# Patch stage of a vision tower: softmax with the keys on partitions, the maxima subtracted by a product

### Which function is being tuned?

```python
h = einsum('bnf,df->bnd', patches(x), W) + b          # patch embedding
n = layernorm(h)
q, k, v = n @ Wq, n @ Wk, n @ Wv                      # 16 heads, 4 key/value groups, 16 wide
q, k = rope(q), rope(k)
p = softmax(einsum('bhqd,bhkd->bhqk', q, k) / sqrt(256))
h = h + einsum('bhqk,bhkd->bhqd', p, v) @ Wo
x = layernorm(h)
```

### What does the change do?

TensorE computes the scores of a tile twice. The first time they are as before, and VectorE only takes their maxima, into a table that is transposed and copied. The second time the operands are exchanged, so that the keys are on partitions, and a product of a table of 0 and -1 with the transposed maxima is added into the same PSUM. ScalarE takes the exponential straight from there. v and a block of ones are the stationary operands of the product with the probabilities; the result already has features on partitions, and no transpose of probabilities or attention follows. The sums arrive broadcast over the features, and are inverted by ScalarE (logarithm and exponential) and one Newton step on VectorE, which gives the negative inverse; the residual subtracts. The copy of k under a mask goes from VectorE to ScalarE. The rotary embedding's last addition, in the patch stage and in the layer stage, is one instruction with a reversed operand where it was two.

```diff
             def scores(n, s):
...
-                wait_for(pe, pt_ready, 2 * n)
+                wait_for(pe, exp_done, 2 * n)
...
-            def transpose_probs(n, s, rl):
-                wait_for(pe, exp_done, 2 * n + rl + 1)
-                for t in range(2 * rl, 2 * rl + 2):
-                    for img in range(2):
-                        cols = slice(img * P, (img + 1) * P)
-                        mm = pe.transpose(sc[:, t, cols], probs[:, s, t, cols], identity[:, :])
-                mm.then_inc(pt_done, 1)
+            def transpose_peaks(n, s):
+                wait_for(pe, peaks_ready, 2 * (n + 1))
+                pe.transpose(sc[:, 0, 2 * P:3 * P], top[:, s].rearrange("p t x -> p (t x)"), identity[:, :]).then_inc(peaks_turned, 1)
+
+            def shifted_scores(n, s):
+                wait_for(pe, peaks_kept, n + 1)
+                for img in range(2):
+                    cols = slice((2 + img) * P, (3 + img) * P)
+                    for t in range(4):
+                        rows = slice(32 * t, 32 * t + 32)
+                        pe.matmul(sc[:, t, cols], k_diag[rows, s, img].rearrange("p g k -> p (g k)"),
+                                  qT[rows, s, img].rearrange("p a q -> p (a q)"), start=True, stop=False)
+                    for t in range(4):
+                        rows = slice(32 * t, 32 * t + 32)
+                        mm = pe.matmul(sc[:, t, cols], shift[rows, img], topT[rows, s], start=False, stop=True)
+                        if img == 1 and t % 2 == 1:
+                            mm.then_inc(shifted_done, 1)
 
             def mix(n, s):
-                wait_for(pe, pt_ready, 2 * (n + 1))
+                wait_for(pe, exp_done, 2 * (n + 1))
...
-                for pair in range(8):
-                    img, t = pair // 4, pair % 4
-                    at = pair * 2 * (HD + 1)
-                    mm = pe.matmul(ao[:, at:at + 2 * (HD + 1)], probsT[:, s, t, img * P:(img + 1) * P],
-                                   v_diag[:, s, img, t % 2].rearrange("p g d -> p (g d)"), start=True, stop=True)
+                for img in range(2):
+                    for t in range(4):
+                        cols = slice(img * P, (img + 1) * P)
+                        pe.matmul(ao[32 * t:32 * t + 32, cols], v_diag[:, s, img, t % 2], probs[:, s, t, cols], start=True, stop=True)
+                for t in range(4):
+                    mm = pe.matmul(ao[32 * t:32 * t + 32, 2 * P:4 * P], ones[:, :], probs[:, s, t], start=True, stop=True)
                 mm.then_inc(pv_done, 1)
-
-            def transpose_attn(n, s):
...
             def step(t, i, s, has, late):       # TensorE
                 if has(3):
                     scores(t - 3, 1 - s)
+                if has(1):
+                    transpose_x(t - 1, 1 - s)
                 if has(0):
                     embed(t, s, i)
-                if has(1):
-                    transpose_x(t - 1, 1 - s)
-                if has(4):
-                    transpose_attn(t - 4, s)
                 if has(3):
-                    transpose_probs(t - 3, 1 - s, 0)
+                    transpose_peaks(t - 3, 1 - s)
+                if has(2):
+                    transpose_qk(t - 2, s)
                 if has(1):
                     project(t - 1, 1 - s)
                 if has(3):
-                    transpose_probs(t - 3, 1 - s, 1)
-                if has(2):
-                    transpose_qk(t - 2, s)
+                    shifted_scores(t - 3, 1 - s)
                 if has(4):
                     output(t - 4, s)
                 if has(3):
...
+            def spread_k(n, s):                 # ScalarE, was VectorE
+                half = GROUPS * HD
+                for rl in range(2):
+                    for par in range(2):
+                        ins = nc.scalar.activation(k_diag[rl * half:(rl + 1) * half, s, :, par],
+                                                   xq[0:half, 2 * P:3 * P].rearrange("p (g k) -> p g k", g=2),
+                                                   ACT.Copy, scale=k_mask[0:half, par:par + 1])
+                ins.then_inc(kd_ready, 1)
+
+            def keep_peaks(n, s):
+                wait_for(act, peaks_turned, n + 1)
+                wait_for(act, shifted_done, 2 * (n - 1))
+                nc.scalar.copy(topT[:, s], sc[:, 0, 2 * P:3 * P]).then_inc(peaks_kept, 1)
+
+            def exponent(n, s):
                 wait_for(act, pv_done, n - 1)
+                for rl in range(2):
+                    wait_for(act, shifted_done, 2 * n + rl + 1)
+                    nc.scalar.activation(probs[:, s, 2 * rl:2 * rl + 2], sc[:, 2 * rl:2 * rl + 2, 2 * P:4 * P], ACT.Exp,
+                                         scale=scale).then_inc(exp_done, 1)
+
+            def invert(n, s):
+                wait_for(act, pv_done, n + 1)
+                nc.scalar.activation(log_den[:], ao[:, 2 * P:4 * P], ACT.Ln).then_inc(inv_steps, 1)
+                wait_for(act, inv_steps, 2 * n + 1)
+                wait_for(act, norm_steps, after(n, 2 * (n - 1) + 2))
+                nc.scalar.activation(near_inv[:], log_den[:], ACT.Exp, scale=-1.0).then_inc(inv_steps, 1)
...
             def step(t, i, s, has, late):       # ScalarE
                 if has(2):
                     spread_v(t - 2, s)
-                if has(3):
-                    exponent(t - 3, 1 - s, 0)
+                if has(4):
+                    invert(t - 4, s)
                 if has(1):
                     keep_xT(t - 1, 1 - s)
                 if has(3):
-                    exponent(t - 3, 1 - s, 1)
-                if has(4):
-                    keep_aT(t - 4, s)
-                if has(3):
-                    keep_probsT(t - 3, 1 - s, 0)
-                    keep_probsT(t - 3, 1 - s, 1)
+                    keep_peaks(t - 3, 1 - s)
                 if has(2):
                     keep_qT(t - 2, s)
+                    spread_k(t - 2, s)
+                if has(3):
+                    exponent(t - 3, 1 - s)
...
-                for e in range(2):
-                    nc.vector.tensor_tensor(qk[:, s, :, e], by_cos[:, :, e], by_sin[:, :, 1 - e], ALU.add).then_inc(rope_steps, 1)
+                nc.vector.tensor_tensor(qk[:, s], by_cos[:], by_sin[:, :, ::-1], ALU.add).then_inc(rope_steps, 2)
...
-            def soften(n, s):
...
+            def peaks(n, s):
+                wait_for(dve, peaks_turned, n - 1)
                 for rl in range(2):
                     wait_for(dve, scores_done, 2 * n + rl + 1)
...
+                    nc.vector.tensor_reduce(top[:, s, 2 * rl:2 * rl + 2, 0:4],
+                                            sc[:, 2 * rl:2 * rl + 2, 0:2 * P].rearrange("p t (c k) -> p t c k", k=SEQ),
+                                            AX.X, ALU.max).then_inc(peaks_ready, 1)
 
             def divide(n, s):
...
+                wait_for(dve, inv_steps, 2 * (n + 1))
+                nc.vector.tensor_tensor(close[:], ao[:, 2 * P:4 * P], near_inv[:], ALU.mult).then_inc(norm_steps, 1)
                 wait_for(dve, norm_steps, 2 * n + 1)
...
+                wait_for(dve, at_ready, n)
+                nc.vector.scalar_tensor_tensor(minus_inv[:], close[:], 2.0, near_inv[:], ALU.subtract, ALU.mult).then_inc(norm_steps, 1)
+                wait_for(dve, norm_steps, 2 * n + 2)
+                wait_for(dve, y_done, n - 1)
+                nc.vector.tensor_tensor(aT[:, s].rearrange("p a g q -> p g a q"), ao[:, 0:2 * P].rearrange("p (g a q) -> p g a q", g=2, a=2),
+                                        minus_inv[:].rearrange("p (g a q) -> p g a q", g=2, a=2), ALU.mult).then_inc(at_ready, 1)
...
             def step(t, i, s, has, late):       # VectorE
                 if has(0):
                     beside(t)
+                if has(3):
+                    peaks(t - 3, 1 - s)
                 if has(4):
                     divide(t - 4, s)
-                if has(3):
-                    soften(t - 3, 1 - s)
...
-                if has(2):
-                    spread_k(t - 2, s)
...
             def rope(n, s, r, late):            # layer stage
...
-                for e in range(2):
-                    nc.vector.tensor_tensor(qk[:, s, :, e], by[:, 0, :, e], by[:, 1, :, 1 - e], ALU.add).then_inc(rope_steps, 1)
+                nc.vector.tensor_tensor(qk[:, s], by[:, 0], by[:, 1, :, ::-1], ALU.add).then_inc(rope_steps, 2)
```

### What did one profiled run look like?

The page is one execution under the profiler, slowest core; times in us unless marked ns, Lnnn a source line. Parts: engine busy times, 40 slices in busy tenths (PEclk is TensorE's granted clock), DMA queues, the critical chain, the costliest instruction groups (busy, mean ns, idle before and its releaser), DMA issues. The chain is left out here.

```text
span 1221.2 us, 28747 instructions
## 1 busy us (share of the span) xinstructions
PE 1092.7 (89%) x8047; PEld 776.4 (64%) x8047; DVE 997.0 (82%) x3190; ACT 681.1 (56%) x1706; POOL 327.2 (27%) x1026
## 2 busy tenths in 40 slices
PE   6999999999789999920499999999999999899998
PEld 4788878888654444400388655555555555799997
DVE  4899999999747769989643699999999998777774
ACT  1444343444334359989343378787877777444442
POOL 0124434334100000000000344344444443433330
PEclk9999999999879999965699999999999999799999
DMA  5111111110000014666200010000000000000000
GB/s 206 52 41 40 39 39 39 39 41 23 2 0 1 0 40 175 207 195 209 65 1 0 1 44 0 0 0 1 2 2 0 0 0 1 6 28 26 26 26 31
DMA packets 23721, 50.19 MB, mean 41 GB/s; under 512 B 3536, under 2 KB 8688, under 8 KB 23664
## 3 DMA queue, kind: packets, MB, share of 16 engines
q1 hardware_dynamic: 23520, 48.72, 12.1%
q10 hardware_dynamic: 144, 0.79, 0.2%
HBM read 32.72 MB, written 16.78 MB: 41 GB/s over the span
## 5 line engine op out<-in xcount | busy, mean ns | idle before, releaser
L1894 PE MATMUL down_out<-ffn_down,x_all 128*128 128x256 f32 x312 | 72.2, 393 | 71.3 <-ACT x_all L1878 71.1
L1894 PEld LDWEIGHTS down_out<-ffn_down,x_all 128*128 128x128 f32 x312 | 60.2, 197 | 83.5 <-ACT x_all L1878 72.8
L340 PE MATMUL patch_hy<-patch_w_patch,patch_patches 128*128 128x256 f32 x384 | 97.8, 408 | 7.8 <-DMA patch_patches<-in_patches 7.1
L1157 PE MATMUL layer_pj<-ffn_gate,layer_xT 128*128 128x384 f32 x256 | 99.7, 512 | 1.4 <-ACT layer_xT L1233 1.4
L473 ACT ACTIVATE patch_probs<-patch_probs 128x512 f32<-128x512 f32 x64 | 40.3, 630 | 96.3 <-DVE patch_probs L598 96.3
L340 PEld LDWEIGHTS patch_hy<-patch_w_patch,patch_patches 128*128 128x128 f32 x384 | 75.0, 202 | 23.3 <-DMA patch_w_patch<-in_w_patch 7.1
L1545 PE MATMUL wide_prod<-x_all,ffn_gate 128*128 (+1 forms) x192 | 85.4, 601 | 0.7 <-ACT x_all L1578 0.7
L1545 PE MATMUL wide_prod<-x_all,ffn_up 128*128 (+1 forms) x192 | 82.6, 592 | 0.0
L1239 ACT ACTIVATE layer_probs<-layer_sc 128x512 f32<-128x512 f32 x128 | 69.5, 595 | 1.9 <-PE layer_sc L1179 0.4
L448 ACT COPY patch_v_diag<-patch_v_rows 64x32 f32<-64x32 f32 x128 | 27.9, 218 | 69.0 <-PE patch_ao L379 62.2
L1545 PEld LDWEIGHTS wide_prod<-x_all,ffn_up 128*128 128x128 f32 x192 | 36.5, 190 | 45.9 <-issue 44.5
(11 more groups left out here) (269 smaller groups left out, 2982.5 us busy)
## 6 DMA issues: line engine op xcount, KB each, us to landing
patch_patches<-in_patches SPq DMA_DIRECT2D x32, 384.0 KB, 3.0
up_rows_dram<-wide_magic_x SPq DMA_DIRECT2D x48, 256.0 KB, 2.0
x_all<-up_rows_dram SPq DMA_DIRECT2D x24, 512.0 KB, 4.5
out<-experts_result SPq DMA_DIRECT2D x32, 128.0 KB, 1.7
patch_w_patch<-in_w_patch ACTq DMA_DIRECT2D x1, 768.0 KB, 6.1
patch_ffn_raw<-in_ffn_gate SPq DMA_DIRECT2D x1, 768.0 KB, 6.7
patch_ffn_raw<-in_ffn_up SPq DMA_DIRECT2D x1, 768.0 KB, 8.1
patch_ffn_raw<-in_ffn_down SPq DMA_DIRECT2D x1, 768.0 KB, 9.4
```

The source lines that it names most:

```text
L340: mm = pe.matmul(hy[:, 0:D], patches[:, s, c], w_patch[:, c], start=c == 0, stop=c == PC - 1)
L1157: mm = pe.matmul(pj[:, 0:QKV], xT[:, s, c], w_qkv[late][:, c], start=c == 0, stop=c == KC - 1)
L1894: mm = pe.matmul(out[:, s, 0:D], whole[:, s, c], w_down[:, c], start=c == 0, stop=c == FC - 1)
```

### What were the times without the change?

| | |
|---|---|
| median of 3 runs | 1222.26 us (1217.55 to 1223.16) |
| the profiled execution, and its span | 1223.15 us, 1221.2 us |
| busy over the span: PE, DVE, ACT, POOL | 1092.7, 997.0, 681.1, 327.2 us |
| busy from 200 to 300 us (patch stage): PE, DVE, ACT, POOL | 96.81, 92.52, 40.97, 40.08 us; granted clock 0.98 |
| busy from 740 to 800 us (layer stage): PE, DVE, ACT, POOL | 58.98, 57.73, 48.00, 25.16 us; granted clock 1.00 |

### Did it help?

New time over old: 0.974, so faster.

The changed kernel took 1188.95 us, median of four runs (1188.4 to 1190.88), where the kernel before took 1220.93 us over its four runs: a ratio of 0.974 (95% interval 0.972 to 0.977), 32 us faster. The prediction was 1208 us, with 1197 us as its low end.

The account below looks back on a forecast made before the run. TensorE was taken to set the patch stage's pace, VectorE the layer stage's. Gains of 13 us over 32 steps and 4 us in the layer stage, less about 3 us at start and drain, gave 1208 us, 8 in 10 between 1197 and 1224 us.

Parts of the forecast that it names:

- None of this is on the path: Patch stage: VectorE's about 2 us less work per tile and ScalarE's less than 1 us more change no time.
- TensorE's sum: Patch stage, each step: TensorE work of 3.5 us removed, 3.1 us added, about 0.4 us gained, 13 us over 32 steps.
- The longer chain costs about 3 us at start and drain: Patch stage's start and drain: the longer chain from scores to mix, hidden by nothing there, costs about 3 us.
- 4 us from one addition in the layer stage: Layer stage, VectorE full: one addition of 320 columns saves a second start, about 0.06 us for each of 64 tiles.
- A slower kernel of 1236 us: Patch stage: TensorE waits 1 us more per tile in the maxima-to-exponentials chain, 18 us lost net; slower had chance 0.12.

### Why the time fell twice as far as predicted

The main cause of the measured gain was the end of TensorE's waits on VectorE. Before, VectorE's masked copy of k was often the last thing ready in front of the scores (in one step it ended at 201.23 us and the scores began at 201.34 us, while TensorE's products had ended at 201.03 us). With that copy alone moved to ScalarE, and TensorE's work as before, the kernel took 1205.0 us instead of 1220.6 us, and the mean step fell from 9.73 to 9.12 us: 16.4 us over the 27 steps between the fifth and the last embedding. Of these, 9.6 us are TensorE's idle time (10.0 us became 0.4 us), in front of the scores and in front of the transposes of the probabilities, where VectorE's subtraction came late. Another 3.3 us are two steps of before that ran partly at 1.2 GHz (an execution of the kernel with only the drain filled had one such step); whether the waits brought that clock was not shown. The remaining 3.5 us are busy time, whose ends are modelled.

TensorE's smaller work brought the step from there to 8.87 us, 7.0 us over 27 steps. The drain gave 9.9 us, the stages behind 2.6 us, and 1.9 us were paid at the start: together the 34.0 us between the two profiled spans. This order isn't the only one: with the copy and the two additions put back on VectorE the changed kernel took 1197.0 us, and its steps lost only 2.4 us in all, since VectorE, which no longer subtracts, is nearly in time anyway.

Point by point:

- **"None of this is on the path."** The prediction counted about 2 us less VectorE work for each tile (1.7 us came of it) and gave it no gain, because TensorE was busy 96.8 of 100 us against VectorE's 92.5 us. This step failed: VectorE's relief by the copy alone was worth 0.61 us a step. In a step the work goes back and forth between the two engines: projection, rotary embedding, copy of k, scores, softmax. TensorE was idle only 0.37 us for each tile on average, and nearly all of that was waiting for VectorE, directly or through ScalarE's exponentials. The Trainium skill, "Perfetto Trace Analysis", section Optimization Strategy, advises to look for the gaps on the engine that one optimizes and for what blocks there. This case's trace agrees: the gap in front of the scores was 0.31 us in one step, and with it and its like gone TensorE was busy 100.00 of 100 us.
- **TensorE's sum: 3.5 us out, 3.1 us in, 0.4 us gained for each step.** The forms were right: the product with v and ones took 1.01 us (1.07 forecast), and TensorE waits some 0.3 us for the exponentials (0.5 forecast). The shifted scores took 1.11 us where 1.46 us was summed. But the 3.5 us held 0.31 us of waiting for VectorE in front of the scores as if it were TensorE's work. Without the waits on VectorE TensorE's step was 9.12 us before and is 8.87 us now, the wait for the exponentials included: about 0.25 us, 7 us over 27 steps where the sum had 13 us over 32. The parts that came in were summed too large (the shifted scores by 0.35 us, the wait by 0.2 us) and so were those that went out, so that the difference came out nearer than its parts, partly by luck. That TensorE's own sequence sets the step now was shown with four extra transposes in each step of the changed kernel, about 0.44 us: the step grew by 0.43 us, and the kernel took 1204.75 us.
- **TensorE's work alone does not bring the time.** With VectorE filled up in the changed kernel (two unused reductions of 512 columns and the two additions) the step was 9.32 us and the kernel took 1206.2 us, as TensorE then waited for the normalised x. More than half of the gain was lost, though none of TensorE's savings was taken back.
- **"The longer chain costs about 3 us at start and drain."** At the start it cost 1.9 us net; with the copy of k alone on ScalarE the start was 2.1 us shorter, so that the rest of the change cost 4.0 us there. In the drain the sign was wrong: 54.0 us became 44.1 us. The prediction looked at the chain and not at TensorE's clock, which fell to a mean of 0.81 in the drain of before, where TensorE waits 1.08 us for the attention and 1.55 us for the exponentials in a row. In the changed kernel the mean was 0.96. Six unused products in each of three drain steps of the kernel before brought its clock to 0.96 and its drain to 47.1 us. The Trainium skill, "TensorE: Matmul & The Clock Gate", section What's actually happening, says that the slow state is the default and that activity releases it; the filled drain agrees, with 6.9 us gained by added work. Why the changed kernel's drain keeps the clock with about as little work of TensorE's own (32.2 us busy; the filled drain's 41.7 us, less some 8 us of fill, is about 33.6 us by estimate) and with waits of up to 2.78 us was not tried by itself; it stays open.
- **"4 us from one addition in the layer stage."** From the first to the last projection of that stage 349.2 us became 348.8 us. The addition of 320 columns has a mean of 494 ns there, the two of before took 0.56 us together, so VectorE did save the forecast 0.06 us, but its idle time grew instead, as these rows of the changed kernel show (groups by line, from 710 to 830 us, with mean ns and idle time; and the windows view):

```profile
L1393 DVE TENSOR_TENSOR layer_qk<-layer_turned 128x320 f32<-128x320 f32 x23 | 11.4, 494 | 2.5
```

```profile
700.00:760.00 60.00, 58.94 (x639) 35.13 (x638) 56.96 (x188) 47.88 (x143) 25.26 (x88) 1.00 0.00 0
```

VectorE went from 57.73 to 56.96 of 60 us, TensorE stayed at 58.94 (58.98 before). There the prediction took VectorE's full engine for the limit, the opposite of its mistake in the patch stage. Nor can the 2.6 us of the stages behind be put down to the change: in two variants of the changed kernel that don't touch these stages they took 865.3 us and 867.9 us.
- **A slower kernel of 1236 us.** The prediction's worst case, TensorE waiting 1 us more for each tile in the chain from the maxima to the exponentials, was added up wrongly: 18 us on top of 1222 us are 1240 us. It did not come; the wait there is 0.29 us.

### What carries over to other kernels?

Between two engines that were both over 90% busy, the busy shares did not tell here which one sets the step: look at the few tenths of a microsecond in which the busier one idles, and at which result was ready last there, also where the profile says "issue". Moving that one operation to an idle engine can be worth more than a rebuilding that saves work, and work saved on the busier engine paid in full only once that wait was gone. For a pipeline's drain, count the clock as well as the chain.

### What did the runs show of the hardware?

Work added to TensorE's idle time in the drain of the kernel before made that drain 6.9 us shorter (47.1 us, at a mean granted clock of 0.96 instead of 0.81) (the kernel took 1211.9 us instead of 1219.9 us). The masked copy was slower on ScalarE, 1.25 us in four instructions against 0.83 us in two on VectorE, and still the better place. And the patch stage's two additions, each with both operands in SBUF, took from 0.87 to 1.27 us together in the steps in which GpSimd works on the weights, and 0.56 us in four earlier steps without that work, as the same shape did in the layer stage; this lengthened VectorE's part of a step unevenly.
